# Last experts round three pairs of banks, odd outputs of the last two tiles added by TensorE, conv step spread by a transpose, single stores, calls in another order

## The edit

The conv step goes through a transpose of its own, ahead of the two taps products, instead of a float32 product with a row of ones, and lands in another bank; six of the seven `keep_warm` products after the first twelve go. From sequence 2 on, tiles go round three pairs of banks (the attention's output pair is the third). For tiles 2 and 3 of the last sequence PE adds the four scaled odd outputs and the started `acc` by products with the identity (`sum_odd`), ACT copies the sum to `acc` (`take_sum`), VectorE adds the even experts to that, and its last add writes `out_sb` itself; `add_odd` and `finish` of these two tiles go. They are stored one by one, tile 2 by ACT and tile 3 by SyncE. All engines' lists of calls are in another order; of these the diff below shows parts.

```diff
+        THREE_FROM = 2 * J
+        SUMMED_BY_PE = 2
         def y_slot(b, j):
...
-            if i % 2:
-                return ps_s, (i - 2 if i - 2 > first else None)
-            return ps_y, (i - 2 if i - 2 >= first else first - 1)
+            if i < THREE_FROM:
+                if i % 2:
+                    return ps_s, (i - 2 if i - 2 > first else None)
+                return ps_y, (i - 2 if i - 2 >= first else first - 1)
+            return (ps_o, ps_y, ps_s)[(i - THREE_FROM) % 3], (i - 3 if i > THREE_FROM else None)
...
-            for half in range(2):
-
-                js = slice(half * J // 2, (half + 1) * J // 2)
-                sp.wait_ge(finished[B - 1][half], 2)
-                sp.dma_start(out_rows[B - 1, :, js, :], out_sb[B - 1][:, js, :]).then_inc(out_stored, 16)
-            sp.wait_ge(out_stored, 16 * (B + 1))
+            sp.wait_ge(finished[B - 1][0], 2)
+            sp.dma_start(out_rows[B - 1, :, 0:J // 2, :], out_sb[B - 1][:, 0:J // 2, :]).then_inc(out_stored, 16)
+            sp.wait_ge(finished[B - 1][1], 2)
+            sp.dma_start(out_rows[B - 1, :, J - 1, :], out_sb[B - 1][:, J - 1, :]).then_inc(out_stored, 16)
+            sp.wait_ge(out_stored, 16 * (B + 2))
...
-                    nc.tensor.matmul(ps_taps[0][:, STEP_AT:STEP_AT + 1], one32[:, :], conv_quant[:, :],
-                                     start=True, stop=True)
+            def spread_conv_step():
+                pe.wait_ge(conv_step, 2)
+                nc.tensor.transpose(ps_o[0][:, STEP_AT:STEP_AT + 1], conv_quant[:, :].to_broadcast([1, P]),
+                                    ident[0:1, 0:1]).then_inc(step_mm, 1)
...
+            def sum_odd(j):
+                i = (B - 1) * J + j
+                pe.wait_ge(acc_init, B)
+                pe.wait_ge(y_odd_done, i + 1)
+                at = (ps_a, ps_b)[j % 2][:, j * D:(j + 1) * D]
+                for n in range(HE):
+                    nc.tensor.matmul(at, ident[:, :], y_odd[i // 2 % 4][:, i % 2, n, :], start=(n == 0), stop=False)
+                nc.tensor.matmul(at, ident[:, :], acc[B - 1][:, j, :], start=False, stop=True).then_inc(summed_mm, 1)
...
             spread_rows(1)
-            keep_warm(ps_b, 2)
+            spread_conv_step()
             spread_emb_max()
             spread_taps(0)
             spread_taps(1)
-            keep_warm(ps_b, 2)
             spread_rows(2)
-            keep_warm(ps_b, 3)
+            keep_warm(ps_b, 1)
             embed(0)
...
+            experts(2, 3, 0)
             experts(3, 0, 0)
-            experts(3, 3, 1)
+            sum_odd(2)
             experts(3, 1, 0)
             experts(3, 2, 0)
+            sum_odd(3)
             experts(3, 3, 0)
...
+            def take_sum(j):
+                act.wait_ge(summed_mm, j - (J - SUMMED_BY_PE) + 1)
+                nc.scalar.activation(acc[B - 1][:, j, :], (ps_a, ps_b)[j % 2][:, j * D:(j + 1) * D], ACT.Copy)\
+                  .then_inc(sum_taken, 1)
+
+            def store_tile_2():
+                act.wait_ge(finished[B - 1][1], 1)
+                act.dma_start(out_rows[B - 1, :, 2, :], out_sb[B - 1][:, 2, :]).then_inc(out_stored, 16)
...
             y_out(3, 3)
+            take_sum(2)
+            take_sum(3)
+            store_tile_2()
...
+                from_pe = b == B - 1 and j >= J - SUMMED_BY_PE
...
+                last = from_pe and e == HE - 1
+                ins = nc.vector.scalar_tensor_tensor((out_sb if last else acc)[b][:, j, :],
+                                                     y_slot(b, j)[0][0][:, e * D:(e + 1) * D],
+                                                     combine_y[b][:, j, e:e + 1], before, ALU.mult, ALU.add)
+                ins.then_inc(finished[b][j // 2] if last else acc_step[j % 2], 1)
...
             add_expert(3, 3, 2)
             add_expert(3, 3, 3)
-            finish(3, 2, 1)
-            finish(3, 3, 1)
...
             finish_on_pool(2, 2, 2)
-            add_odd(3, 2, 1)
-            add_odd(3, 3, 1)
             finish_on_pool(3, 0, 2)
```

More of the change, by code:

```diff
@@ L320, in tower_kernel @@
         odd_added = sem("odd_added")
+        summed_mm = sem("summed_mm")
+        sum_taken = sem("sum_taken")
         finished = [[sem(f"finished{b}_{pair}") for pair in range(J // 2)] for b in range(B)]
@@ L482, in embed @@
                     pe.wait_ge(table_ready, 1)
+                if b == 1:
+                    pe.wait_ge(h_scaled, 1)
                 for part in range(2):
@@ L596, in experts @@
                 banks, before = y_slot(b, j)
-                if before is None:
+                if banks is ps_o and before is None:
+                    pe.wait_ge(h2_done, 2 * B)
+                elif before is None:
                     pe.wait_ge(tanh_done, B * J)
@@ L633, in _ @@
             spread_attn_max()
+            embed(3)
             instruction_means()
-            embed(3)
+            mean_products()
             turn_u1(0)
-            mean_products()
+            bias_products()
+            project(0)
             centre_experts(0)
-            project(0)
-            bias_products()
+            spread_weight_max()
             scores(0, 0)
+            spread_bias_max()
             turn_u1(1)
             scores(0, 1)
-            spread_bias_max()
+            centre_gate()
             scores(0, 2)
-            spread_weight_max()
+            project(1)
             scores(0, 3)
-            project(1)
             centre_experts(1)
-            centre_gate()
             scores(1, 0)
@@ L653, in _ @@
             attend(0, 0)
+            attend(0, 1)
             scores(1, 2)
+            attend(0, 2)
+            turn_u1(2)
             scores(1, 3)
-            turn_u1(2)
-            attend(0, 1)
-            attend(0, 2)
             attend(0, 3)
             turn_h2(0, 0)
+            project(2)
+            turn_h2(0, 1)
             attend(1, 0)
-            turn_h2(0, 1)
-            project(2)
             attend(1, 1)
+            gate(0)
             attend(1, 2)
-            gate(0)
             scores(2, 0)
-            turn_u1(3)
             scores(2, 1)
             attend(1, 3)
+            turn_u1(3)
+            experts(0, 0, 1)
+            experts(0, 0, 0)
             scores(2, 2)
-            experts(0, 0, 0)
             project(3)
@@ L682, in _ @@
             attend(2, 0)
+            attend(2, 1)
+            gate(1)
+            experts(0, 1, 0)
+            experts(0, 2, 1)
             scores(3, 2)
-            experts(0, 1, 0)
-            gate(1)
             scores(3, 3)
-            experts(0, 1, 1)
-            attend(2, 1)
             experts(0, 2, 0)
@@ L691, in _ @@
             attend(2, 3)
+            experts(0, 3, 1)
+            experts(0, 3, 0)
             attend(3, 0)
+            turn_combine(1)
             attend(3, 1)
-            turn_combine(1)
-            experts(0, 3, 0)
             bias_rows(1)
-            experts(0, 2, 1)
             attend(3, 2)
+            attend(3, 3)
             turn_h2(2, 0)
             turn_h2(2, 1)
-            experts(0, 3, 1)
-            attend(3, 3)
             turn_h2(3, 0)
+            experts(1, 0, 1)
+            turn_h2(3, 1)
+            experts(1, 0, 0)
+            experts(1, 1, 1)
             gate(2)
-            experts(1, 0, 0)
-            turn_h2(3, 1)
             experts(1, 1, 0)
-            experts(1, 0, 1)
-            experts(1, 1, 1)
             gate(3)
@@ L712, in _ @@
             experts(1, 3, 1)
+            experts(2, 0, 1)
+            experts(2, 1, 1)
             experts(1, 2, 0)
-            experts(2, 0, 1)
+            experts(2, 2, 1)
             experts(1, 3, 0)
-            experts(2, 1, 1)
+            experts(2, 0, 0)
             turn_combine(2)
-            experts(2, 2, 1)
-            bias_rows(2)
-            experts(2, 0, 0)
             experts(2, 3, 1)
             experts(2, 1, 0)
+            bias_rows(2)
             experts(3, 0, 1)
@@ L860, in _ @@
             attn_out()
+            norm_1(1)
+            p_hi(0)
             relu(3)
-            p_hi(0)
-            norm_1(1)
             tanh(0, 0)
@@ L885, in _ @@
             gate_exp(0)
+            norm_1(3)
             tanh(2, 0)
@@ L888, in _ @@
             tanh(2, 1)
-            exp(2, 0)
+            y_out(0, 0)
             tanh(2, 2)
@@ L893, in _ @@
             tanh(2, 3)
+            exp(2, 0)
             exp(2, 1)
+            h2_hi(1)
+            y_out(0, 1)
             tanh(3, 0)
-            h2_hi(1)
             tanh(3, 1)
-            y_out(0, 0)
+            gate_exp(1)
+            y_out(0, 2)
             tanh(3, 2)
             tanh(3, 3)
-            gate_exp(1)
-            y_out(0, 1)
             exp(3, 0)
             exp(3, 1)
+            y_out(0, 3)
             combine_out(1)
-            y_out(0, 2)
             h2_hi(2)
-            y_out(0, 3)
             h2_hi(3)
-            gate_exp(2)
             y_out(1, 0)
@@ L914, in _ @@
             gate_exp(3)
```

(170 more changed lines are left out.)

67 lines of the change are left out of this document (22 added, 45 removed).

## What the kernel has to compute

```python
h = relu(causal_conv2(fake_quant(emb)[tokens], fake_quant(conv)))      # [32, 512, 128]
u = layernorm(h)
h = h + softmax(tanh(u @ W_attn @ u.T)) @ u
x = layernorm(h)
logits = x @ gate_w + router_gamma
combine = top-2 of softmax(logits), zero elsewhere                      # [tokens, 8]
mod[e] = gam[e] * (x @ expert_w[e] + expert_b[e]) + bet[e]              # 8 experts, 128 x 128
out = h + sum over e of combine[:, e] * mod[e]
```

## Baseline

| what | value |
|---|---|
| median of 3 runs | 87.05 us (87.01 to 87.07) |
| the profiled execution, its own time | 87.13 us |
| span in the profile (slowest core) | 85.4 us (cores 83.4 to 85.4) |
| busy PE, DVE, ACT, POOL | 75.0, 68.8, 57.6, 45.4 us |
| granted TensorE clock, mean of core 4 | 0.981 |
| stores of the last half sequences | 128 KB each, 1.8 us from issue to landing |

### One profiled run, no edit

The page is one execution under the profiler, slowest core; times in us unless marked ns, Lnnn a source line. Parts: engine busy times, 40 slices in busy tenths (PEclk is TensorE's granted clock), DMA queues, the critical chain, the costliest instruction groups (busy, mean ns, idle before and its releaser), DMA issues.

```text
span 85.4 us, 1795 instructions; the slowest of 8 cores (83.4 to 85.4 us)
## 1 busy us (share of the span) xinstructions
PE 75.0 (88%) x513; PEld 48.6 (57%) x513; DVE 68.8 (81%) x322; ACT 57.6 (67%) x138; POOL 45.4 (53%) x107
## 2 busy tenths in 40 slices
PE   4999997999999999999999979999989999977000
PEld 3768996496547798884375669688333333311000
DVE  4778196979992079889899599999999999999950
ACT  0692333749999999999899495185698896790000
POOL 5204815065006920757101418439888899999960
PEclk9999999999999999999999999999999999999975
DMA  0288100000000000000000000000003000030303
GB/s 26 44 227 241 29 8 4 0 0 0 0 0 0 12 0 0 0 4 0 0 0 0 8 4 0 0 0 0 0 0 130 0 4 0 0 123 0 123 0 123
DMA packets 3493, 2.37 MB, mean 28 GB/s; under 512 B 494, under 2 KB 3100, under 8 KB 3484
## 3 DMA queue, kind: packets, MB, share of 16 engines
q1 hardware_dynamic: 3162, 2.18, 8.3%
q10 hardware_dynamic: 322, 0.08, 0.5%
HBM read 1.21 MB, written 1.05 MB: 26 GB/s over the span
## 4 chain that ended last, share of the span: by engine, by line
PE 46%; POOL 18%; DVE 13%; ACT 10%; issue 8%; POOLq 0%; DVEq 0%; ACTq 0%
PE ps_o L544 14%; POOL half_sums L1747 9%; PE ps_s L526 5%; PE ps_b L375 5%; PE ps_y L613 5%; ACT y_odd L848 4%; POOL out_sb L1763 3%; ACT th L810 3%; PE ps_a L505 3%; DVE acc L1314 2%; PE ps_a L513 2%; PE ps_o L469 2%; PE ps_y L392 2%; PE ps_a L490 2%; DVE stats L1192 2%
## 5 line engine op out<-in xcount | busy, mean ns | idle before, releaser
L544 PEld LDWEIGHTS ps_o<-u,probs 128*128 128x128 f32 x128 | 15.7, 192 | 1.1 <-issue 0.2
L544 PE MATMUL ps_o<-u,probs 128*128 128x129 f32 x128 | 16.1, 276 | 0.0
L1314 DVE SCALAR_TENSOR_TENSOR acc<-ps_y,combine_y,acc 128x128 f32<-128x128 f32 x40 | 13.8, 344 | 0.4
L848 ACT ACTIVATE y_odd<-ps_y,combine_y 128x128 f32<-128x128 f32 x40 | 11.4, 377 | 2.3 <-PE ps_y L613 1.2
L810 ACT ACTIVATE th<-ps_s,unscale 128x512 f32<-128x512 f32 x16 | 10.7, 682 | 0.3 <-PE ps_s L526 0.3
L1747 POOL TENSOR_TENSOR half_sums<-y_odd 128x512 f32<-128x512 f32 (+1 forms) x9 | 10.3, 1148 | 0.0
L613 PE MATMUL ps_y<-expert_hi,h2T_hi 128*128 128x512 f16 x20 | 7.6, 382 | 1.7 <-DVE acc L1314 1.5
L1314 DVE SCALAR_TENSOR_TENSOR acc<-ps_s,combine_y,acc 128x128 f32<-128x128 f32 x24 | 8.3, 346 | 0.2
L819 ACT ACTIVATE probs<-th 128x1024 f32<-128x1024 f32 x8 | 8.3, 1058 | 0.1
L613 PE MATMUL ps_y<-expert_hi,h2T_lo 128*128 128x512 f16 x20 | 7.6, 379 | 0.0
L613 PE MATMUL ps_y<-expert_lo,h2T_hi 128*128 128x512 f16 x20 | 7.6, 379 | 0.0
(11 more groups left out here) (257 smaller groups left out, 186.6 us busy)
## 6 DMA issues: line engine op xcount, KB each, us to landing
out_dram<-out_sb SPq DMA_DIRECT2D x3, 256.0 KB, 2.0
expert_w<-in_L_ffn_expert_w_dram SPq DMA_DIRECT2D x1, 512.0 KB, 4.4
beta_w<-in_L_ffn_beta_w_dram SPq DMA_DIRECT2D x1, 512.0 KB, 6.6
out_dram<-out_sb SPq DMA_DIRECT2D x2, 128.0 KB, 1.8
attn_w<-n_attention_weights_dram ACTq DMA_DIRECT2D x1, 64.0 KB, 2.9
emb<-in_L_tok_emb_weight_dram SPq DMA_DIRECT2D x1, 56.0 KB
y<-in_x_dram ACTq DMA_DIRECT2D x1, 8.0 KB, 2.1
emb<-in_L_tok_emb_weight_dram SPq DMA_DIRECT2D x1, 6.5 KB
```

The lines of the kernel that those rows point to most:

```text
L544: last = nc.tensor.matmul(o, probs[b % 2][:, t, s * P:(s + 1) * P], u1[b][:, t, 0:D + 1], start=(t == 0), stop=(t == J - 1))
L848: last = nc.scalar.activation(y_odd[i // 2 % 4][:, i % 2, n, :], y, ACT.Copy, scale=combine_y[b][:, j, HE + n:HE + n + 1])
L1314: nc.vector.scalar_tensor_tensor(acc[b][:, j, :], y_slot(b, j)[0][0][:, e * D:(e + 1) * D], combine_y[b][:, j, e:e + 1], acc[b][:, j, :], ...
```

## Measured

Run time went down by 5.1%.

The kernel takes 82.8 us (median of four executions, 82.4 to 91.89) against 87.06 us before. Its time is 0.949 of that before, with an interval of 0.944 to 0.954: 4.4 us less. The 91.89 us execution is left out of the ratio, since the cores of one die held a mean granted clock of 0.83 to 0.89 in it; the other three took 82.40, 82.53 and 83.06 us.

A forecast was written before the change was run, and what follows sets the result against it. It took PE to bound the start and VectorE and GpSimd the end: 87.05 - 2.07 (end) - 0.9 (start) - 0.1 (moved calls, worded as plus) = 83.98, so 84.0 us was predicted, between 82.8 and 85.3.

The forecast's parts named there:

- The direction: Whole kernel: the change makes it faster, chance 0.93, against 0.02 for the same and 0.05 for slower.
- the largest term: End of the kernel: both finishes leave VectorE and both odd sums leave GpSimd, 2.07 us off the path.
- the term for the third bank pair and the moved calls: Bank pairs keep VectorE fed with almost no idle time to win; other moved calls 0.1 us.
- The start: Before the embedding: fewer empty products on PE, counted as 0.9 us, most of it handed through to the end.
- The tail: Last VectorE add writes the output itself, ending near 80.75 us instead of 82.82: 2.07 us off the path.
- The condition: Late in the kernel: VectorE's adds keep their place, on which the 2.07 us at the end depends.
- The store after the last add: End of the kernel: this store was expected to cost what it costs now, no change.
- The three bank pairs: Late expert adds: they should keep VectorE fed, with almost no idle time left to win; no separate size.
- TensorE's clock would rise later: Start, fewer empty products: alone or with mid-kernel waits over 3 us in all, time near 87.6 us; slower 0.05.
- the new order makes engines wait in the middle: ScalarE and VectorE wait mid-kernel: alone or with a later clock over 3 us, near 87.6 us; slower 0.05.

## Afterwards

### Why the prediction was wrong

The forecast was 84.0 us with a range of 82.8 to 85.3; the kernel takes 82.65 us by the ratio (82.8 by the median), 4.4 us less than before where 3.1 were forecast. The direction and the largest term were right. The step that failed is the term for the third bank pair and the moved calls: put at 0.1 us, it brought 2.1 in the late stage, which runs from VectorE's start of `acc` of sequence 1 to its last expert add. The start was put too high (0.9 us, of which at most 0.15 was left when the late stage began), and the shorter store, 0.5 us, was put at nothing.

**What the time came from.** The main cause is the last two tiles: GpSimd's odd sums and VectorE's two finishes no longer stand behind the last add. With these sums, the finishes and the two half stores put back, the changed kernel took 85.4 us instead of 82.65, some 2.7 us of the 4.4. The second cause is VectorE's late stage, 2.1 us shorter. But the tail pays only where the products come early: put alone on the kernel before, it took 87.11 us, against 87.23 before, since TensorE ran the identity products ahead of a tile's even experts and VectorE waited 1.48 and 0.64 us. With a third bank pair added the second wait went and the time was 86.28 us; the first, 1.52 us, went only with the new order. And the new order needs the third pair: without it the changed kernel took 93.51 us.

**The tail: 2.07 us off the path, if VectorE's adds keep their place.** The size held: the last add ended at 80.71 and the last finish at 82.84 us before, 2.13 us. The condition was treated as granted. In the old order the adds do not keep their place: with the tail alone the last one ended at 83.06 us. The condition was met only through the other parts of the change, which the prediction gave next to no weight; it said that TensorE and ScalarE had room for the new chain, and TensorE's fixed order had none at that spot. That GpSimd would be done before the last add was right: its last sum ended at 77.86 us, VectorE's last add at 78.45.

**The store after the last add, put at no change.** It is about 0.5 us shorter: from VectorE's end to the end of the span 2.5 us before, 2.0 after. Before, two stores came ready within 0.15 us of one another, as GpSimd's last sum ended at 82.70 us and VectorE's at 82.84; they were issued one behind the other, the last one 0.27 us after its data was ready. Now the last is issued at once, with half the bytes, and lands in 1.6 us instead of 1.8. With the tail alone on the kernel before, the span ended 2.0 us after VectorE as well.

**The three bank pairs, with almost no idle time left to win, and the moved calls, 0.1 us (worded as plus, and taken off in the sum).** This is the step that failed. From the start of `acc` of sequence 1 to the last add VectorE took 25.42 us before and 23.31 after, 2.1 us less, while it was 98 and 99% busy. The prediction was right that little idle time was left (0.60 us before, 0.28 after), and wrong that nothing else could be won there. First, VectorE has five instructions fewer in this stretch (113 for 118: two adds of sequence 0, two residual steps and a reciprocal now come earlier), which is an estimated 1.2 us at the 0.26 us that such an add or step takes from start to start. Second, the adds go in turn: in the last two sequences four adds still follow an add to their own tile at once, nine did before, and each costs 0.38 instead of 0.26 us, which makes 0.6. Third, VectorE's waits for others are some 0.2 us shorter (0.15 and 0.10 us before, 0.07 after). What is left, about 0.1 us, has no name. How much turning can cost was measured: with the 32 adds of the last two sequences sorted by tile, the changed kernel took 84.93 us, 2.3 us more. The split of the 2.1 us is worked out from the traces; no kernel tried its parts one by one.

**The start: 0.9 us, most of it handed through to the end.** The embedding came 0.78 us earlier (7.80 to 7.02 us, core 1), and the scores of the first sequence 1.05 us; some of the latter is the clock, since on that core the products became fast at 9.5 us after and at 10.0 before. At the start of the late stage only 0.15 us of the lead was left. Even that is not the start's for certain. On a core of the changed kernel with two bank pairs, which is the same kernel up to there, the products became fast at 10.1 us, as late as before. Its scores came at 18.75 us, 0.8 earlier than before, and its late stage began at 55.39 against 55.29. So the whole lead was spent between the scores and the late stage. In that stretch, 36.65 us long instead of 35.75, the changed kernel has more work: VectorE was busy 29.39 us instead of 28.38 and TensorE 36.49 instead of 34.88. Part of it is the work that VectorE no longer has in the late stage. The six empty products are worth some 0.3 us: with them put back the changed kernel took 82.94 us. Start and moved calls were forecast at 1.0 us together and brought 2.26 on core 1 (0.15 and 2.11); both sizes were wrong, not the sum alone.

**The rivals of the prediction.** One was that with fewer empty products TensorE's clock would rise later. It did not. In each execution TensorE's products become fast early on some cores and late on the others: on the late cores this was at 10.0 to 10.5 us before and at 9.2 to 9.5 after, on the early ones at 4.5 to 6.1 before and at 4.4 to 4.7 after. There the clock then stayed up. On the eighth core it rose at 4.0 us but was at half again between 7.5 and 10.7 us, and that core's span was 80.6 us against 80.2 to 80.4 of the late ones. The other was that the new order makes engines wait in the middle. The stretch between scores and late stage did grow, by 0.9 us, but with more work in it, and it cost about what the start had won, on the early cores 0.1 to 0.2 us more.

### What to carry to other kernels

A busy share of 98 or 99% doesn't say that an engine is at its limit: look at the start-to-start time of its dependent instructions, and put an independent one between them where the buffers allow it. A step taken off the end pays only if what replaces it doesn't stand ahead of work that the critical engine needs, in a queue that runs in order; so look at what is queued behind the new instructions, and not only at whether that engine has idle time. Order and number of buffers are one decision: the changed kernel, 4.4 us faster than the one before with three bank pairs, was 6 us slower than it with two.

### What the runs showed of the hardware

The cores of one execution fall in two groups by how early TensorE's products become fast. Before, four cores had spans of 83.4 or 83.5 us and four of 85.3 or 85.4; after, 79.0 or 79.1 and 80.2 to 80.6. The time is that of the second group. The gap arises at the start: before, the scores of the first sequence stood at 17.7 to 17.8 us in the first group and at 19.5 to 19.6 in the second, and the late stage took 25.4 to 25.5 us on all eight cores. In the first group the products of the embedding's first half take 0.61 us for eight (the rate of 2.4 GHz), in the second 1.06 (1.2 GHz). The granted clock reads 1.00 there in both groups, as its record begins with the first rise, so the products' own times tell the groups apart. Core 0 and core 1 of the kernel before, TensorE, one row of each:

```profile
6.96 0.61 PE L490 MATMUL ps_a<-table_hi,onehot 125*128 125x128 f16 x8 [0.17 <-DVE table_hi L986]
```

```profile
7.80 1.06 PE L490 MATMUL ps_a<-table_hi,onehot 125*128 125x128 f16 x8
```

On core 7 of the kernel after the granted clock can be followed both ways, as it rose at 4.0 us. The stretches below have, after the busy times, the granted clock: full before 7.3 us with PE busy 2.31 of 3.30 us, half from 7.5 to 10.7 with PE busy without a gap, full again from 10.8.

```profile
4.00:7.30 3.30, 2.31 (x26) 1.63 (x25) 3.02 (x14) 2.77 (x6) 0.15 (x1) 1.00 0.61 147
7.50:10.70 3.20, 3.20 (x33) 3.20 (x32) 2.36 (x12) 1.22 (x3) 2.49 (x14) 0.50 0.58 162
10.80:14.00 3.20, 2.77 (x37) 2.48 (x35) 2.36 (x14) 1.14 (x4) 1.74 (x6) 1.00 0.04 12
```

That the moment at which products become fast varies from run to run for one kernel is stated by the Trainium skill, "TensorE: Matmul & The Clock Gate", The HAM clock gate; the spans agree: core 0 of the kernel after took 79.0 us in one execution and 80.2 in the next. Whether the empty products that the change removed keep a fall like that of core 7 away stays open. In the four profiles of kernels without them five of 32 cores showed one near 7 us, in the four profiles of kernels with them none of 32 did. But all five had risen at 3.8 to 4.2 us, and of the kernels with the empty products only two cores rose that early. What the fall costs is small beside the rest (80.6 against 80.2 to 80.4 us of span).
